# Another order for the work up to the first maximum, block-diagonal matrices from packed entries, and other quads for the feed-forward quarters

## The chip, the cores and the metric

One core of a Trainium2 chip runs the whole program, in one launch. The metric is the device time in microseconds (us). Five engines work side by side, each in its own order of instructions: TensorE (PE, its weight loads PEld), VectorE (DVE), ScalarE (ACT), GpSimd (POOL) and SyncE (SP, which issues DMAs). They meet at semaphores alone.

## What is computed

Two transformer layers on 8 batch rows of 1024 tokens with 256 features, in fp32. With xn the normalized x, each layer is x + attention(xn) + feed-forward(xn):

```python
x = L0_attn_encodings                                   # (8, 1024, 256)
xn = _layernorm(x, axis=-1)
x = x + _L0_attn_ref(xn, ...) + _L0_ffn_ref(xn, ...)    # causal attention, 16 heads; one of 8 experts per token
xn = _layernorm(x, axis=-1)
x = x + _L1_attn_ref(xn, ...) + _L1_ffn_ref(xn, ...)    # attention without a mask; up, butterfly, gelu, butterfly, down
```

A butterfly over 1024 features is ten stages, each of which mixes pairs with 2x2 matrices. Stages 0 to 6 mix within 128 features, so that together they are eight 128x128 blocks on a diagonal; stages 7 to 9 mix across the blocks. Both butterflies are linear, so they can be multiplied into the matrices W_exp and W_con once.

## The kernel before

A **block** is one layer of one batch row; there are 16, in the order L0 b0, L0 b1, L1 b0, L0 b2, L1 b1 and so on, and L1 b6, L1 b7 last. A block has four **quads** (periods) of four heads, so there are 64 quads. For a quad, `qk` makes queries and keys (2 halves), `qk_rest` splits each into three bf16 parts (ACT, DVE and POOL one after another, over the single buffers `rest` and `part`), `stack` copies the parts with 12 DMAs into `qstack` and `kstack`, and a second product follows in two passes. The first pass (`max`, L933) multiplies and DVE takes row maxima (L1250); `max_join` and `max_turn` put them, through three small DMAs, into three more rows of `qstack`, against rows of ones in `kstack`. The second pass is `score` (L901), exp on ACT (L1106), a causal mask on POOL (L1658, layer 0), the product with the values (L920) and `heads`.

Around these lie the fillers, all on two banks (`FILLS`): layer norm with its turns, the router with its ranks, a `scatter` of the tokens to their experts in DRAM (eight indirect DMAs from POOL), 15 expert tiles per layer-0 block, `gather` and `combine`, the metric of a layer-1 block (`met1`, `met2`), and its feed-forward in four quarters (`ffn_stages`: ffn1 L1045, gelu, ffn2 L1055).

The order on every engine is static. `stages()` (L511) gives each piece a due time in units of quads, in nine streams; `spread` lays a list evenly over a stretch. `Desk.run` (L461) then walks through them with a table of costs (`PE_COST`, `AFTER`, `LANDING`): of the PE pieces that could start now it takes the one due first, and of the others any that is ready, however early. Each engine's program goes through that one list and waits on semaphores; an instruction that waits holds up all behind it on its engine.

The start, in that list: load, layer norm, turns and the POOL addition `ln_bias` of block 0, router, ranks and scatter; queries and keys of quad 0; load of block 1, values; queries and keys of quad 1; the first pass of quad 0. POOL makes constants first (L1621), the rows of ones of the three `kstack` at the end of them, and DVE waits for all of these before its first stage (L1238). SP issues all weights before any stage (L789 to L812).

The butterflies of the weights are folded in over the first four and a half quads (`up_stages` L189, `down_stages` L197). The eight blocks of 128x128 start as identities in `normT`; for each of 7 stages and each half, SP loads 512 KB of entries, spread over the partitions, and DVE (up, L1575 to L1579) or POOL (down, L1739 to L1743) does four multiplications and two additions on 128x256. PE then multiplies the blocks into the weights (`fold`, L1077), and `high` does stages 7 to 9 on ACT and DVE.

## Time and profile before

| | us |
|---|---|
| median of 3 runs | 4379.8 |
| lowest and highest | 4377.31 and 4386.19 |
| the profiled execution: its own time | 4397.9 |
| the profiled execution: its span | 4396.2 |
| PE busy | 4036.5 (92%) |
| DVE busy | 2955.8 (67%) |
| ACT busy | 2351.4 (53%) |
| POOL busy | 830.8 (19%) |

Times in the rows are microseconds from the start of the span, unless marked ns. A line's number is that of the kernel before. The engine named behind an arrow is what ended the idle time. A quad is given here by the stretch between the first scores of two neighbours.

### The profile page before, as it was taken

The page shows a single profiled execution, that of the slowest core. Times are in us where ns is not written, and L with a number is a line of the kernel's source. Part 1 is how long each engine was busy: PE and PEld are TensorE (multiplying, and loading weights), DVE is VectorE, ACT ScalarE, POOL GpSimd, SP SyncE. Part 2 cuts the span into 40 slices and gives each one's busy share as a digit, 9 for nine tenths or more (in the row PEclk, how much of TensorE's full clock was granted, in tenths as well). Part 3 has the DMA queues.
Part 4 walks back from the last instruction along what each step waited for, and adds up shares of the span by engine and source line. Part 5 has one row for each costly group of instructions (what it writes and reads, how often), then busy time and mean ns, then how long its engine had stood idle before and what let it go on. Part 6 is the DMA issues. An engine that isn't in the chain of part 4 may idle for free.

```text
span 4396.2 us, 60337 instructions
## 1 busy us (share of the span) xinstructions
PE 4036.5 (92%) x21728; PEld 1894.8 (43%) x21728; DVE 2955.8 (67%) x6255; ACT 2351.4 (53%) x4437; POOL 830.8 (19%) x921
## 2 busy tenths in 40 slices
PE   5788999989999899998899989999889998999997
PEld 3333544335443444434444344443444344444442
DVE  5786567765776657776577656776567765776773
ACT  1345455544556445564455654556446654555665
POOL 4442211212110121202211022121211112110000
PEclk8799999999999999999999999999999999999999
DMA  6453232342213422333223332133223333211210
GB/s 178 105 136 64 74 68 42 66 91 56 30 43 71 86 37 39 57 68 77 36 39 51 69 74 38 35 56 75 69 32 49 61 76 66 28 36 15 32 23 10
DMA packets 173690, 259.63 MB, mean 59 GB/s; under 512 B 32592, under 2 KB 98384, under 8 KB 172112
## 3 DMA queue, kind: packets, MB, share of 16 engines
q1 hardware_dynamic: 167248, 238.98, 28.9%
q0 software_dynamic: 6144, 16.79, 1.5%
q8 instruction: 173, 2.83, 0.3%
q14 instruction: 125, 1.02, 0.1%
HBM read 108.60 MB, written 44.83 MB: 35 GB/s over the span
## 4 chain that ended last, share of the span: by engine, by line
PE 70%; DVE 10%; DMA 7%; issue 5%; POOL 3%; SPq 3%; ACT 2%; POOLq 0%; DVEq 0%; ACTq 0%
PE pv L920 15%; PE score L901 14%; PE max L933 12%; PE fill L1055 5%; DVE maxes L1250 5%; PE fill L992 4%; PE fill L1045 4%; PE fill L1021 2%; PE fill L1029 2%; PE fill L981 2%; PE fill L1037 2%; ACT prob L1106 2%; DMA moved<-sorted_y,place 2%; DMA x_tile<-sorted_x 1%; PE fill L1000 1%
## 5 line engine op out<-in xcount | busy, mean ns | idle before, releaser
L1106 ACT ACTIVATE prob<-score 128x512 f32<-128x512 f32 (+3 forms) x3584 | 1844.1, 552 | 1420.5 <-PE score L901 1402.9
L1250 DVE TENSOR_REDUCE maxes<-max 128x1 f32<-128x512 f32 (+3 forms) x3584 | 2049.1, 625 | 615.1 <-PE max L933 395.3
L933 PE MATMUL max<-kstack,qstack 96*128 96x512 bf16 (+3 forms) x3584 | 1140.2, 365 | 194.1 <-DVE maxes L1250 178.7
L901 PE MATMUL score<-qstack,kstack 99*128 99x512 bf16 (+3 forms) x3584 | 1195.6, 365 | 40.6 <-ACT prob L1106 30.3
L920 PE MATMUL pv<-prob,values 128*17 128x512 f32 (+3 forms) x7168 | 882.4, 565 | 33.4 <-POOL prob L1658 31.2
L901 PEld LDWEIGHTS score<-qstack,kstack 99*128 99x128 bf16 x3584 | 333.5, 98 | 807.5 <-ACT prob L1106 558.9
L933 PEld LDWEIGHTS max<-kstack,qstack 96*128 96x128 bf16 x3584 | 347.2, 99 | 704.6 <-DVE maxes L1250 441.6
L1658 POOL TENSOR_SCALAR_AFFINE_SELECT prob<-prob 128x512 f32<-128x512 f32 x256 | 166.3, 650 | 1109.0 <-ACT prob L1106 1107.9
L1055 PE MATMUL fill<-wcon,hid 128*128 128x256 f32 x1024 | 272.0, 398 | 0.0
L920 PEld LDWEIGHTS pv<-prob,values 128*17 128x17 f32 x7168 | 119.6, 96 | 340.8 <-issue 246.3
L1045 PE MATMUL fill<-normT,wexp 128*128 128x256 f32 x1024 | 257.9, 381 | 8.3 <-DVE rest L1479 8.3
L1672 POOL TENSOR_SCALAR part<-rest 128x512 bf16<-128x512 f32 x128 | 80.1, 626 | 866.7 <-DVE rest L1491 861.1
L936 PE MATMUL max<-causal,ident_bf 128*128 128x128 bf16 x1024 | 225.9, 226 | 0.0
L1055 PEld LDWEIGHTS fill<-wcon,hid 128*128 128x128 f32 x1024 | 201.8, 199 | 50.2 <-issue 10.2
L1045 PEld LDWEIGHTS fill<-normT,wexp 128*128 128x128 f32 x1024 | 188.8, 190 | 50.1 <-issue 12.6
L1668 POOL TENSOR_TENSOR rest<-rest,part 128x512 f32<-128x512 f32 x64 | 74.2, 1159 | 564.9 <-DVE part L1498 564.9
L1674 POOL TENSOR_TENSOR part<-rest,part 128x512 bf16<-128x512 f32 x128 | 148.6, 1161 | 10.7
L992 PE MATMUL fill<-srcT,w0qk 128*128 128x512 f32 x256 | 142.1, 645 | 2.5 <-DVE rest L1491 1.0
L981 PE MATMUL fill<-w_tile,xT_tile 128*128 128x256 f32 x480 | 136.2, 409 | 0.0
L992 PE MATMUL fill<-srcT,w1qk 128*128 128x512 f32 x256 | 130.6, 606 | 1.5 <-DVE hid L1550 1.4
L936 PEld LDWEIGHTS max<-causal,ident_bf 128*128 128x128 bf16 x1024 | 102.5, 100 | 60.1 <-issue 7.9
L1029 PE MATMUL fill<-normT,wm 128*128 128x512 f32 x256 | 120.0, 599 | 0.0
(185 smaller groups left out, 3337.1 us busy)
## 6 DMA issues: line engine op xcount, KB each, us to landing
qstack<-part SPq DMA_DIRECT2D x384, 128.0 KB, 6.1
kstack<-part SPq DMA_DIRECT2D x384, 128.0 KB, 6.5
w_tile<-in_expert_w SPq DMA_DIRECT2D x120, 384.0 KB, 3.1
x_tile<-sorted_x SPq DMA_DIRECT2D x120, 128.0 KB, 3.1
sorted_y<-y_tile SPq DMA_DIRECT2D x120, 128.0 KB, 1.7
acc<-in_x SPq DMA_DIRECT2D x8, 1024.0 KB, 5.5
x_scratch<-acc SPq DMA_DIRECT2D x32, 256.0 KB, 2.0
acc<-x_scratch SPq DMA_DIRECT2D x8, 1024.0 KB, 4.8
```

What stands on the lines that cost most here:

```text
L901: pe.matmul(c.score[n_score % N_SCORE][:, c0:HALF], c.kstack[slot][0:SROWS + MROWS, j, kt * P:(kt + 1) * P], c.qstack[slot][0:SROWS + MROW ...
L920: m = pe.matmul(c.pv[32 * j:32 * j + VC, c0:HALF], c.values[bi % 2][:, kt, QH * quad + j, :], c.prob[o.rank["score", (n, hq, kt, 3)] // QH ...
L933: m = pe.matmul(bank[:, 0:width], c.qstack[slot][0:SROWS, j, t * P:(t + 1) * P], c.kstack[slot][0:SROWS, j, half * HALF:half * HALF + widt ...
L936: m = pe.matmul(bank[:, width - P:width], c.ident_bf[:], c.causal[:], start=False, stop=True)
L981: m = pe.matmul(bank[:, 0:D], c.xT_tile[:, k, :], c.w_tile[:, k, :], start=(k == 0), stop=(k == KC - 1))
L992: m = pe.matmul(bank[:], c.wqk[L][:, i, quad, :], c.srcT[bi % 2][:, i, half * HALF:(half + 1) * HALF], start=(i == 0), stop=last)
L1029: m = pe.matmul(bank[:], c.wm1[:, i, mt * P:(mt + 1) * P], c.normT[:, i, half * HALF:(half + 1) * HALF], start=(i == 0), stop=last)
L1045: m = pe.matmul(bank[:, i * QUARTER:(i + 1) * QUARTER], c.wexp[:, k, (2 * hp + i) * P:(2 * hp + i + 1) * P], c.normT[:, k, q * QUARTER:(q ...
L1055: m = pe.matmul(bank[:, half * D:(half + 1) * D], c.ffn_hidden()[:, ht, half * P:(half + 1) * P], c.wcon[:, ht, :], start=(ht == 0), stop= ...
L1106: act.activation(c.prob[step_ % 2][:, j, c0:HALF], c.score[n_score % N_SCORE][:, c0:HALF], ACT.Exp, scale=SCALE).then_inc(s["act_exp"], 1)
L1250: dve.tensor_reduce(c.maxes[n % 2][:, half, j, t:t + 1], c.max[n_max % N_MAX][:, 0:width], AX, ALU.max, negate=True).then_inc(s["dve_max"], 1)
L1658: pool.affine_select(out=view, in_=view, compare_op=ALU.is_ge, fill=0.0, base=0, pattern=[[0, QH], [1, P]], channel_multiplier=-1).then_in ...
```

## The change

- **The start.** In the list, the queries and keys of quad 0 come right behind the turns; then load of block 1, router and ranks, values, and only then scatter and `ln_bias` of block 0; then queries and keys of quad 1. ACT instead of POOL writes the rows of ones, and first of all it does one exp on `logit`. DVE waits for the constants, the first weights and that exp at the router and not before its first stage. For quad 0 alone, ACT issues the six DMAs of `kstack` and SP those of `qstack`. The first `heads` of each layer-0 block waits for that block's scatter.
- **The matrices.** `fly` is one stage per chain on DVE. The host repeats entries of the weights into `fly_up` and `fly_down` (128 x 2032 each, by indexing); SP loads `fly_up` and also W_exp with the first weights, and `fly_down` into the same place when the up chain is made. Six multiplications on 32, 64, ... 1024 columns make the blocks' entries. POOL has no `fly` left. `high` of the down chain comes behind the load, and its temporary is another half of `hid`.
- **The feed-forward.** Before, the quarters of a layer-1 block are due in quads 2 and 3 of the layer-0 block ahead of it and in its own quads 0 and 1. After, they are due in quad 3 ahead of it and in its own quads 0, 2 and 3; block 14 keeps its old places, and the last block goes from (14, quad 2), (14, quad 3), (15, 0), (15, 1) to (14, 3), (15, 0), (15, 2), (15, 3). The metric is due over n+0.4 to n+1.2 instead of to n+1.0. Expert tiles have a stream of their own, and those of quad 1 of a layer-0 block are due over all of it, not its first half.

```diff
@@ up_stages, down_stages, costs
+FLY_AT = [HT * (2 ** (k + 1) - 2) for k in range(LOW + 1)]
-    out = [("bcon", ())] + [("high", (DOWN, st, g)) for st in range(HIGH) for g in range(2)]
-    out += [("fly", (UP, k, half)) for k in range(LOW) for half in range(2)]
-    out += [("fold_bias", ()), ("high_bias", ()), ("up_load", ())] + [("fold", (UP, b2)) for b2 in range(4)]
+    out = [("bcon", ()), ("fly", (UP,)), ("fold_bias", ()), ("high_bias", ())] + [("fold", (UP, b2)) for b2 in range(4)]
...
-    return [("fly", (DOWN, k, half)) for k in range(LOW) for half in range(2)] + [("fold", (DOWN, b2)) for b2 in range(4)]
+    out = [("down_load", ())] + [("high", (DOWN, st, g)) for st in range(HIGH) for g in range(2)]
+    return out + [("fly", (DOWN,))] + [("fold", (DOWN, b2)) for b2 in range(4)]
...
+    "load": [("sp", 0.1)], ..., "down_load": [("sp", 0.7)], "fly": [("dve", 3.9)],
-        return [("dve", 3.3)] if args[0] == UP else [("pool", 4.9)]
@@ stages
-    chain += spread([("load", (0,))] + norm_a(0) + norm_b(0) + router_stages(0), -2.0, -1.3)
-    ahead += spread(qk_stages(0), -1.3, -1.0)
-    chain += spread([("load", (1,))] + four("values", 0), -1.0, -0.3)
-    ahead += spread(qk_stages(1), -1.0, -0.5)
+    chain += spread([("load", (0,))] + norm_a(0) + [x for x in norm_b(0) if x[0] != "ln_bias"], -2.0, -1.7)
+    ahead += spread(qk_stages(0), -1.7, -1.4)
+    chain += spread([("load", (1,))] + router_stages(0)[:-1] + four("values", 0) + [("scatter", (0,)), ("ln_bias", (0,))], -1.3, -0.5)
+    ahead += spread(qk_stages(1), -1.2, -0.5)
...
-        if q in (2, 3) and more:
-            parts = ffn_stages(nb, q - 2) if layer_of(nb) == 1 else expert_stages(nb, 4 * (q - 2), 4 * (q - 1)) if bi else []
-        if q == 0:
-            parts = ffn_stages(bi, 2) + (ffn_stages(bi, 3) if pair else []) if layer_of(bi) == 1 else expert_stages(bi, 8, 12) if bi > 1 else []
-        if q == 1 and not pair:
-            parts = ffn_stages(bi, 3) if layer_of(bi) == 1 else expert_stages(bi, 12, NTILE) if bi > 1 else []
+        if more and layer_of(nb) == 1:
+            if q == 1:
+                metric += spread(metric_stages(nb), n + 0.4, n + 1.2)
+            if nb == NBL - 2 and q >= 2:
+                bulk += spread(ffn_stages(nb, q - 2), n + 0.2 * (3 - q), n + 1)
+            elif q == 3:
+                bulk += spread(ffn_stages(nb, 0), n, n + 1)
+        if layer_of(bi) == 1:
+            if pair:
+                bulk += spread(ffn_stages(bi, 2) + ffn_stages(bi, 3), n, n + 1) if q == 0 else []
+            elif q != 1:
+                bulk += spread(ffn_stages(bi, max(q, 1)), n, n + (0.9 if q == 3 else 1))
...
+        elif layer_of(bi) == 0 and q <= 1:
+            tiles += spread(expert_stages(bi, 8 + 4 * q, min(12 + 4 * q, NTILE)), n, n + 1)
+        elif more and layer_of(nb) == 0 and q >= 2:
+            tiles += spread(expert_stages(nb, 4 * (q - 2), 4 * (q - 1)), n + (0.25 if q == 2 else 0), n + 1)
@@ sync_program
-    for half in range(2):
-        fly_load(UP, 0, half)
-        fly_load(DOWN, 0, half)
+    for dst, src in ((c.fly_w, a["fly_up"]), (c.bexp[:], a["b_exp"]), (c.high_w[:], a["high"]), (c.wcon[:], a["wcon"]),
+                     (c.up, a["wexpT"])):
+        sp.dma_start(dst, src).then_inc(s["weights_fly"], 16)
...
-                sp.dma_start(c.kstack[slot][rows, :, :], c.part[pk][k0:k0 + 64, :]).then_inc(s[f"stack_in{slot}"], 16)
+                if n:
+                    sp.dma_start(c.kstack[slot][rows, :, :], c.part[pk][k0:k0 + 64, :]).then_inc(s[f"stack_in{slot}"], 16)
...
+        elif kind == "down_load":
+            sp.wait_ge(s["dve_fly"], o.after("dve_fly", "fly", UP))
+            sp.dma_start(c.fly_w, a["fly_down"]).then_inc(s["weights_down"], 16)
@@ scalar_program
+    act.wait_ge(s["pool_const"], POOL_CONSTS)
+    act.activation(c.logit[:, 0, :], c.power[:, 0, :], ACT.Exp).then_inc(s["act_warm"], 1)
+    for x in c.kstack:
+        act.copy(x[SROWS:SROWS + MROWS, :, :]..., c.ones[SROWS:SROWS + MROWS, :]...).then_inc(s["act_ones"], 1)
...
+        elif kind == "stack" and args == (0,):
+            act.wait_ge(s["pool_lo"], o.after("pool_lo", "qk_rest", 0, 1))
+            for r, pk in enumerate(K_ORDER):
+                act.dma_start(c.kstack[0][r * BLK:(r + 1) * BLK, :, :], c.part[pk][64:P, :]).then_inc(s["stack_in0"], 16)
@@ vector_program
-    dve.wait_ge(s["pool_const"], POOL_CONSTS)
-    dve.wait_ge(s["weights_first"], 16 * FIRST_WEIGHTS)
...
+            if bi == 0:
+                dve.wait_ge(s["pool_const"], POOL_CONSTS)
+                dve.wait_ge(s["weights_first"], 16 * FIRST_WEIGHTS)
+                dve.wait_ge(s["act_warm"], 1)
...
+            if layer(n) == 0 and (quad, hq) == (0, 0):
+                dve.wait_ge(s["scattered"], 16 * TT * (L0_BLOCKS.index(bi) + 1))
...
+        elif kind == "fly":
+            chain, = args
...
+            for k in range(1, LOW):
+                w = c.fly_w[:, FLY_AT[k]:FLY_AT[k + 1]]
+                to = c.fly_rows[chain] if k == LOW - 1 else c.fly_t[chain][:, k % 2 * HALF:k % 2 * HALF + HT * 2 ** (k + 1)]
+                if k > 1:
+                    dve.wait_ge(s["dve_fly"], had + k - 1)
+                dve.tensor_tensor(to..., w..., packed...to_broadcast(...), ALU.mult).then_inc(s["dve_fly"], 1)
+                packed = to.rearrange("p (h m) -> p h m", h=HT)
@@ gpsimd_program
-    pool.memset(c.kstack[0][SROWS:SROWS + MROWS, :, :], 1.0).then_inc(s["pool_const"], 1)
...
-        elif kind == "fly" and args[0] == DOWN:
...
```

## Rows read from the trace of the kernel before

**Rows 1.** Stretches: us, PE, PEld, DVE, ACT, POOL busy, PEclk, DMA share, GB/s.

```profile
0.00:66.40 66.40, 27.72 (x90) 20.31 (x91) 25.97 (x85) 5.05 (x8) 30.68 (x56) 0.92 0.80 233
66.40:107.40 41.00, 33.65 (x130) 15.02 (x131) 31.81 (x73) 4.47 (x8) 12.38 (x14) 0.75 0.47 88
107.40:368.50 261.10, 208.72 (x1183) 98.43 (x1184) 201.31 (x457) 124.21 (x280) 108.67 (x138) 0.86 0.48 109
```

**Rows 2.** The same for quads 17, 18, 19, 22, 61, 62 and 63.

```profile
1239.90:1320.00 80.10, 79.72 (x416) 40.07 (x416) 60.73 (x132) 44.70 (x77) 21.73 (x18) 0.96 0.19 34
1320.00:1379.80 59.80, 57.07 (x301) 19.35 (x300) 45.09 (x83) 38.58 (x72) 5.33 (x6) 0.97 0.37 69
1379.80:1433.10 53.30, 52.58 (x322) 19.76 (x323) 32.54 (x72) 38.16 (x72) 3.55 (x4) 1.00 0.38 68
1556.90:1645.20 88.30, 79.10 (x390) 43.80 (x389) 43.19 (x81) 36.24 (x68) 21.66 (x25) 0.94 0.21 33
4210.30:4273.40 63.10, 61.72 (x328) 25.10 (x328) 49.27 (x88) 41.17 (x70) 3.63 (x4) 1.00 0.25 34
4273.40:4323.30 49.90, 48.09 (x258) 13.16 (x257) 38.52 (x68) 36.02 (x67) 0.00 (x0) 1.00 0.01 1
4323.30:4396.20 72.90, 49.21 (x260) 16.17 (x260) 13.43 (x38) 38.93 (x72) 2.80 (x4) 0.97 0.04 15
```

**Rows 3.** Groups on PE, quads 0 to 3: busy, mean ns, idle before and its end.

```profile
L933 PE MATMUL max<-kstack,qstack 96*128 96x512 bf16 (+1 forms) x208 | 65.5, 359 | 21.3 <-DVE maxes L1250 20.7
L920 PE MATMUL pv<-prob,values 128*17 128x512 f32 (+3 forms) x376 | 44.0, 543 | 12.9 <-POOL prob L1658 12.8
```

**Rows 4.** A DVE wait in quad 21: start, duration, instruction, idle before it.

```profile
1512.34 2.71 DVE L1282 BATCH_NORM_STATS2 stats<-acc 128x6 f32<-128x256 f32 x8 [8.20 <-DMA acc<-x_scratch]
```

**Rows 5.** Instructions of the start in order of time.

```profile
11.80 3.51 POOL L1645 MEMSET kstack<- 3x4096 bf16 x1
15.37 0.41 DVE L1282 BATCH_NORM_STATS2 stats<-acc 128x6 f32<-128x256 f32 x1 [13.45 <-issue]
...
21.67 1.94 PE L944 MATMUL fill<-ident,tok 128*128 128x128 f32 x8 [21.67 <-DVE tok L1300]
...
25.93 0.59 ACT L1122 COPY srcT<-fill 128x512 f32<-128x512 f32 x1 [0.72 <-PE fill L944]
27.51 3.75 PE L992 MATMUL fill<-srcT,w0qk 128*128 128x512 f32 x4 [0.77 <-ACT srcT L1122]
31.06 6.83 PE L963 MATMUL fill<-rw,srcT 128*128 128x8 f32 x32
...
48.16 9.44 PE L954 MATMUL fill<-w0v,srcT 128*128 128x256 f32 x32 [2.56 <-DVE rest L1491]
48.90 1.15 POOL L1674 TENSOR_TENSOR part<-rest,part 128x512 bf16<-128x512 f32 x1
...
57.56 0.60 SPq L823 DMA_DIRECT2D kstack<-part  x1
...
66.40 0.29 PE L933 MATMUL max<-kstack,qstack 96*128 96x128 bf16 x1 [8.80 <-DMA kstack<-part]
```

**Rows 6.** Loads of blocks 0 and 1 (tile acc, start to 32 us).

```profile
DMA to landing us min/median/max: 5.7/8.0/10.3
```

**Rows 7.** Two stretches of the start, columns as in rows 1.

```profile
36.00:40.00 4.00, 3.03 (x11) 2.42 (x12) 2.04 (x4) 0.00 (x0) 1.24 (x1) 1.00 0.76 251
...
52.00:56.00 4.00, 4.00 (x18) 3.43 (x18) 1.45 (x4) 0.00 (x0) 3.04 (x3) 0.90 1.07 135
```

**Rows 8.** Instructions on tile normT alone (the butterflies), columns as in rows 1.

```profile
107.40:315.10 207.70, 1.92 (x16) 1.86 (x16) 43.89 (x85) 0.00 (x0) 53.47 (x73) 0.84 0.50 120
```

**Rows 9.** A DVE operation on 512 columns, from the end.

```profile
4380.79 0.69 DVE L1541 TENSOR_TENSOR acc<-moved,acc 128x512 f32<-128x512 f32 x1 [0.82 <-POOL moved L1723]
```

**Rows 10.** The two groups of the feed-forward, whole span, columns as in rows 3.

```profile
L1055 PE MATMUL fill<-wcon,hid 128*128 128x256 f32 x1024 | 272.0, 398 | 0.0
L1045 PE MATMUL fill<-normT,wexp 128*128 128x256 f32 x1024 | 257.9, 381 | 8.3 <-DVE rest L1479 8.3
```

More of the change, by code:

```diff
@@ L270, in needs @@
     if kind == "heads":
-        return [("product", (*args, key_tiles(*args) - 1))]
+        out = [("product", (*args, key_tiles(*args) - 1))]
+        return out + ([("scatter", (a // NQ,))] if layer(a) == 0 and a % NQ == 0 else [])
     if kind == "max":
@@ L605 @@
 }
-FLY_LANES = ("dve", "pool")
 class Order:
@@ L1777, in qk_cols, with fly_factors @@
         return np.stack(pick, -2)
+    def fly_factors(w, chain):
+        i, out = np.arange(P), []
+        for k in range(LOW):
+            stage = k if chain == UP else LOW - 1 - k
+            z, m = 2 ** stage, np.arange(2 ** k)
+            block, bit, low = P // 2 * np.arange(HT), i >> stage & 1, i % z
+            if chain == UP:
+                pair = block[None, :, None] + (i // (2 * z) * z)[:, None, None] + m[None, None, :]
+                out.append(w[stage][pair, :, bit[:, None, None]].transpose(0, 1, 3, 2).reshape(P, -1))
+            else:
+                pair = block[None, :, None] + (m * z)[None, None, :] + low[:, None, None]
+                out.append(w[stage][pair, bit[:, None, None], :].reshape(P, -1))
+        return np.concatenate(out, 1)
     w0 = g["L0_attn_attn_W"].reshape(D, H, 3, HS)
```

152 lines of the change are left out of this document (46 added, 106 removed).

## The prediction

> **What bounds the kernel now.** I read the span in stretches first: the start up to the first maximum, from there to the first score, the first four quads. The chain of waits says which engine ends a wait, but the stretches say where PE does nothing, and that is what a change of order can win. Up to 66.4 us PE is busy for 27.7 us; to the first score at 107.4 us for 33.7 of 41.0; in quads 0 to 3 for 208.7 of 261.1, with DVE at 201.3 beside it [rows 1]. Later the quads are PE's: quad 17 has 0.4 us without PE, quads 18 and 19 2.7 and 0.7, quad 22, a third quad of layer 0, 9.2 [rows 2]. So there are three regions. In the start a chain through several engines and DMAs sets the time. In the first quads PE mostly waits for DVE (20.7 us in front of `max`) and for POOL's mask (12.8 us) [rows 3]. From then on it is PE's own work, with some long waits in layer-0 blocks where DVE stands in front of a DMA, such as 8.2 us for the load of the next block [rows 4].
>
> **The start.** Now: the data of block 0 is issued at 0.8 us and the faster of the two loads lands 5.7 us after its issue [rows 6], yet DVE's first statistics come at 15.37 us, when POOL's last memset of `kstack` is over (11.80 + 3.51) [rows 5]. The change takes the three memsets off POOL and the wait off DVE, so I put the statistics at 6.5 us. The first turns follow 6.3 us behind (21.67 - 15.37 [rows 5]), at 12.8 us. Here ACT becomes late. Its constants were before the memsets, so they are ready at about 11.8 - 2 x 3.55 = 4.7 us; then come the exp with its table load, which so leaves the path, and three copies of 4096 columns. No row has one: POOL needs 3.51 us for the same rows, and ACT's 0.59 us for 512 columns [rows 5] would be 4.7 us for eight times as many. I take 3.7, nearer to POOL's since a fixed part of each ACT instruction is paid once and not eight times; ACT is free at 17 us (15 to 20). The copies of the turns, ready to go at 13.9 us, wait 3 us and end at about 20 us, against 27.5 us now, where PE's next work starts (27.51 [rows 5]). That is 7.5 us.
>
> Then queries and keys of quad 0 run without the router between their halves: two times 3.75 us on PE [rows 5]. Behind the first half come ACT (0.7), DVE (0.7) and POOL (0.6 + 1.2), and POOL is no longer in `ln_bias`; the second half's DVE step waits for POOL's last part, at about 27 us, and its own last part is out at 31 us, against 48.90 + 1.15 = 50.05 us [rows 5]: 19 us earlier.
>
> Now the 12 copies of `stack`. From 50.05 to 66.40 us they take 16.3 us, of which SP's 12 issues are 8.1 us (to 57.56 + 0.60 [rows 5]). Two queues save half of that. But the copies now meet the weights: at 36 to 40 us the DMA engines are still 76% busy with them, and while the copies ran, at 52 to 56 us, beside the first scatters, the share was 1.07 [rows 7]. The load of block 1 (1 MB) now stands behind the copies, which ends the weights about 3 us earlier, at some 37 us. The ends are 31 + 12.3 = 43.3 us (issue alone) and 37 + 14 = 51 us (the copies only start when the weights end). I take 45.5: `kstack` has a queue of its own and need not wait for the weights. The first maximum is then **21 us earlier** (15 to 23).
>
> The Trainium skill says that DMAs issued from SP and ACT run on the same 16 engines and interleave, so that a second issuer saves only the sequencer's issue time (DMA: Bandwidth & Descriptors, Issuing engines are not separate DMA queues). The share of 1.07 agrees; by a halved transfer the sum would have the first maximum at 39 us, by the rule at 43.
>
> PE's fillers in that gap, the router (6.83) and the values (9.44), are 16.3 us [rows 5] between 27.5 and 45.5 us: hidden, with 1.7 us over; if the copies land at 43 they become the bound. From the first maximum to the first score I keep the 41.0 us [rows 1]. The scatter is now behind the values, so about two expert tiles leave this stretch for quad 0; what they free here they cost there. The POOL `ln_bias` moves into this stretch; its cover is that the reductions read PSUM, and without that cover it costs its own 4.5 us.
>
> **The butterflies.** In quads 0 to 2 they hold DVE for 43.9 us and POOL for 53.5 [rows 8]. The new ones are six products of 32 to 1024 columns, 2016 in all, for each chain: by 0.69 us for 512 [rows 9] at least 2.7 us, at most 4.8 (1.38 for 1024, 0.69 for each of the others); I take 3.9, the cost list's own number and inside these. DVE loses 44 - 8 = 36 of 201 us. What PE gains of that is bounded by nothing and by its waits: 52.4 us without PE in these quads [rows 1], of which 20.7 are for DVE in front of `max`; POOL's 12.8 [rows 3] are mostly behind the scatter, which stays. I take 18 of the DVE waits and a few us for a clock that was 0.86: **20 us** (0 to 40). SP loses 28 loads of 512 KB, 24 of them behind a wait for DVE or POOL, and gains two of 1 MB. What DVE newly waits for is `fly_down`, 1 MB that SP issues after the up chain; a load of that size took 5.7 to 10.3 us [rows 6]. It stands in the list behind that load's landing, but if SP is held up, DVE and every maximum behind it wait for it; up to 8 us, inside the 0 to 40.
>
> **The feed-forward.** A quarter is (272.0 + 257.9) / 32 = 16.6 us of PE [rows 10]. In six pairs of blocks one quarter leaves quad 2 of layer 0 and one leaves quad 1 of layer 1; one each arrives in quads 2 and 3 of layer 1. What an added quarter costs I take from two neighbours that differ by it: 63.1 (quad 61) - 49.9 (quad 62) = 13.2 us [rows 2]. Quad 18 gets 13; quad 19, with 0.7 us left, 15. From quad 22 goes 15. From quad 17 goes less: DVE has 60.7 us there [rows 2], 57 after the move, and no quad in the rows runs DVE at over 0.8, so I take it from 80 to 69, minus 11. Sum +2 per pair, and 0 to +4 within what I can tell: call it +2 for all, since spreading also thins the crowd in quad 22 (-10 to +25 over six pairs).
>
> The Trainium skill says that matmul busy time is a bad measure of how near TensorE is to its limit, because matmuls are pipelined (Trainium Kernel Development and Optimization, Performance Expectations). The 13.2 us beside 16.6 agree; by full busy time the pair would lose 7 us more, by the rule nothing.
>
> At the end, quad 58 and quad 61 lose 13 each, 62 gains 13, and 63 gains less: it has no maxima, and 23.7 of its 72.9 us are without PE [rows 2], partly the tail. I take +5, with gelu on an ACT that sets its pace: **-8 us** (-13 to 0).
>
> **Sum.** -21 - 20 + 2 - 8 = -47 us of the profiled execution's 4397.9 us, which is 18.1 above the median. On the median of 4379.8: **4333 us**.
>
> **Rivals.**
> *Stalls dissolve.* The long waits in layer-0 blocks come from DMAs that meet; quad 22 loses 9.2 us so [rows 2]. With the quarter gone the gathers may miss the copies: -7 in six blocks, 4333 - 42 = 4291. For it: nothing in the list models that meeting. Against: the load that costs 8.2 us [rows 4] keeps its place. 0.17.
> *Only the start gains.* The first quads stay long, because the scatter, a clock of 0.86 and ACT's pace replace DVE: 4333 + 20 = 4353. 0.18.
> *The moved quarters cost (slower).* In quads 18 and 19 they cost their full 16.6 each, and quads 17 and 22 give back only 11 and 10, since DVE and DMAs set their ends: +12 per pair, 6 x 12 - 2 = +70, 4403. It decides from +8.5 per pair on. For it: DVE's 60.7 us in quad 17. Against: the 13.2 us of quads 61 and 62. 0.10.
> *The list does not follow the due times*, since any filler that fits is taken early: quarters stay about where they were; +6, which is inside the forecast.
>
> **Numbers.** The forecast has 0.50 (4310 to 4352); the three rivals 0.45; the rest, in which the gains just cancel, 0.05. A measurement of this kernel tells 0.2%, 9 us, from no change. Faster 0.50 + 0.17 + 0.18 = 0.85, same 0.05, slower 0.10. The range, 4288 to 4374, leaves out the slower rival, half of the cancelled case and the far ends.
>
> **What would show it.** First statistics at 6 to 7 us; first maximum at 43 to 51; first score near 86; quads 0 to 3 in about 240 us with fewer DVE waits before `max`; quads 17 and 22 near 69 and 73 us, 18 and 19 near 73 and 68. It is wrong if the first maximum is later than 55 us, or if a pair of blocks (quads 16 to 23) is more than 8 us off its present time.

## The result, and the profile after

The median of four runs is 4270.4 us (4269.3 to 4271.5), against 4383.0 us (4377.3 to 4386.7) for four of the kernel before on the same chip: a ratio of 0.9744, interval 0.9727 to 0.9761. That is 112.6 us, where 47 on the median of before were forecast; the time lies 18 us below the range. The profiled execution after took 4269.6 us (span 4267.8), 128.4 us less than the profiled span before. A sum of stretches of the two traces shows where:

| stretch | before | after | difference | forecast |
|---|---|---|---|---|
| to the first score | 107.3 | 88.3 | -19.0 | -21 |
| quads 0 to 3 | 261.2 | 222.0 | -39.2 | -20 |
| quads 4 to 15 | 801.5 | 800.9 | -0.6 | 0 and a sixth of the +2 |
| quads 16 to 55 | 2658.3 | 2596.8 | -61.5 | the rest of the +2 |
| quads 56 to 63 | 567.9 | 559.8 | -8.1 | -8 |

The profiled execution of before stands 15 us above its median, and part of that lies in the middle: e2 to e4 below, which leave the middle as it was, have 2641.4 to 2651.0 us there, so that its gain is rather 45 to 61 us.

The start and the end came out as priced. The first quads gained twice the term, and the steady middle, where nothing was expected, gave nearly half of the whole. These are the stretches of after, in the columns of [rows 1]: the start to the first maximum, to the first score, quads 0 to 3, and quads 16 to 55.

```profile
0.00:49.80 49.80, 23.52 (x86) 16.60 (x86) 16.22 (x67) 15.98 (x12) 8.59 (x45) 0.88 0.95 291
49.80:88.30 38.50, 31.66 (x115) 13.42 (x116) 30.83 (x68) 2.06 (x3) 15.98 (x13) 0.63 0.49 83
88.30:310.30 222.00, 196.99 (x1185) 93.87 (x1184) 162.10 (x400) 124.91 (x284) 50.33 (x59) 0.91 0.38 72
1111.20:3708.00 2596.80, 2457.53 (x13566) 1159.59 (x13567) 1790.51 (x3813) 1449.78 (x2737) 470.22 (x496) 0.98 0.31 57
```

The same view of the kernel before for quads 16 to 55, which had no row until now:

```profile
1170.00:3828.30 2658.30, 2488.49 (x13540) 1171.87 (x13541) 1805.61 (x3810) 1453.15 (x2735) 470.35 (x495) 0.96 0.30 55
```

PE does the same matmuls in both (some records are missing from either trace). Of the 61.5 us, 30.5 are time without PE (169.8 to 139.3, span less busy) and 31.0 are PE's own busy time, at a granted clock of 0.98 instead of 0.96. So the gain has two halves: shorter waits, and the same work at a higher clock. Which wait it is stands in the groups on PE over these quads, before and then after: the idle time in front of `max` for DVE fell by 36.1 us, from 116.0 to 79.9, more than PE's idle time as a whole. By quads the gain is not even: the five quads like 22, third quads of layer 0, lose 117 us in all, and the other 35 gain 55, since the work that left had to go somewhere.

```profile
L933 PE MATMUL max<-kstack,qstack 96*128 96x512 bf16 (+1 forms) x2240 | 709.8, 364 | 117.5 <-DVE maxes L1250 116.0
```

```profile
L922 PE MATMUL max<-kstack,qstack 96*128 96x512 bf16 (+3 forms) x2238 | 696.6, 361 | 83.2 <-DVE maxes L1235 79.9
```

**Where that wait was.** In quad 22 before, at 88.3 us the longest of [rows 2], DVE stands before a `combine`, and PE's `max` behind it. First DVE, POOL's gather and the last of SP's stack copies, then PE, all from the timeline (start, duration, instruction, idle before it):

```profile
1610.82 0.88 DVE L1468 SCALAR_TENSOR_TENSOR acc<-moved,gates,acc 128x256 f32<-128x256 f32 x2 [7.93 <-DMA moved<-sorted_y,place]
...
1601.25 0.95 POOL L1713 DMA_INDIRECT moved<-sorted_y,place  x1 [4.70 <-issue]
...
1601.11 0.60 SPq L823 DMA_DIRECT2D kstack<-part  x1
...
1612.36 0.50 PE L933 MATMUL max<-kstack,qstack 96*128 96x384 bf16 x1 [6.81 <-DVE maxes L1250]
```

The gather was issued while the twelve stack copies (1594.00 to 1601.71) went out. Two stretches around it, in the columns of [rows 1], show the second half of the price: PE does nothing from 1606 to 1609 us at a granted clock of 1.00, and from 1609 to 1616 us the clock is 0.52, that is, almost wholly at the lower of its two levels (1.2 instead of 2.4 GHz).

```profile
1606.00:1609.00 3.00, 0.00 (x0) 0.00 (x0) 0.00 (x0) 0.18 (x1) 0.00 (x0) 1.00 1.17 122
1609.00:1616.00 7.00, 3.64 (x14) 2.40 (x14) 2.87 (x6) 0.60 (x1) 0.00 (x0) 0.52 0.05 8
```

After, a gather still stands beside the stack copies of that quad, which go out from 1545.64 us on; but DVE has maxima to take meanwhile, and waits 2.85 us:

```profile
1552.27 0.95 POOL L1699 DMA_INDIRECT moved<-sorted_y,place  x1 [0.31 <-issue]
...
1561.92 0.88 DVE L1457 SCALAR_TENSOR_TENSOR acc<-moved,gates,acc 128x256 f32<-128x256 f32 x2 [2.85 <-DMA moved<-sorted_y,place]
```

From the end of the gather's issue to its `combine` it is 8.7 us in after (1553.22 to 1561.92) and 8.6 before (1602.20 to 1610.82). The transfer has not become faster; what went is that DVE stands idle for it.

Quads 17, 18, 19, 22 and 61 to 63 of after, against [rows 2]:

```profile
1185.80:1268.90 83.10, 76.41 (x377) 31.34 (x376) 56.44 (x121) 40.60 (x74) 19.01 (x16) 0.88 0.22 39
1268.90:1330.50 61.60, 61.25 (x333) 26.01 (x332) 43.99 (x80) 42.47 (x73) 3.55 (x4) 1.00 0.29 48
1330.50:1386.60 56.10, 55.16 (x334) 21.34 (x332) 33.92 (x75) 37.47 (x71) 3.55 (x4) 1.00 0.40 76
1517.90:1581.70 63.80, 61.41 (x337) 31.98 (x334) 36.30 (x75) 32.64 (x62) 18.17 (x21) 1.00 0.28 45
4076.90:4145.60 68.70, 67.89 (x359) 31.05 (x357) 51.75 (x97) 41.55 (x71) 4.33 (x5) 1.00 0.22 31
4145.60:4195.30 49.70, 47.78 (x258) 13.20 (x257) 37.73 (x67) 36.25 (x67) 0.00 (x0) 1.00 0.01 1
4195.30:4267.80 72.50, 49.18 (x260) 16.12 (x260) 13.42 (x38) 38.87 (x72) 2.80 (x4) 0.97 0.04 15
```

Three things are to be seen. Quad 22 has its clock at 1.00 and is 24.5 us shorter, with 53 matmuls less (337 against 390). And the moved quarters are not where they are due: a quarter is 64 matmuls (2048 of `ffn1` and `ffn2` in 32), but quad 18 has 32 more than before (333 against 301) and quad 19 has 12 more; quad 61 even grew, from 63.1 to 68.7 us, where 13 less were forecast. And quad 17 has a clock of 0.88 with hardly a long wait; what that is shows under e16.

### The profile page after: what moved, and what is told of

It reads as the page before. It is cut to its first block, busy times and chain, and to the rows that moved or that the text cites. A ratio compares the mean times of both kernels' runs of the same rounds, so it can differ in the third digit from the quotient of the medians.

```text
span 4267.8 us, 60113 instructions
## 1 busy us (share of the span) xinstructions
PE 3980.9 (93%) x21728; PEld 1869.0 (44%) x21728; DVE 2895.3 (68%) x6182; ACT 2356.8 (55%) x4441; POOL 755.3 (18%) x832
## 3 DMA queue, kind: packets, MB, share of 16 engines
q1 hardware_dynamic: 152272, 225.60, 28.8%
## 4 chain that ended last, share of the span: by engine, by line
PE 70%; DVE 9%; issue 6%; DMA 6%; ACT 4%; POOL 3%; SPq 3%; POOLq 0%; DVEq 0%; ACTq 0%
PE pv L909 16%; PE score L890 14%; PE max L922 11%; DVE maxes L1235 5%; PE fill L1044 4%; PE fill L1034 4%; PE fill L981 4%; PE fill L1010 2%; PE fill L1018 2%; PE fill L1026 2%; PE fill L970 2%; ACT prob L1100 2%; PE fill L943 2%; DMA x_tile<-sorted_x 1%; SPq L813 1%
## 5 line engine op out<-in xcount | busy, mean ns | idle before, releaser
L922 PE MATMUL max<-kstack,qstack 96*128 96x512 bf16 (+3 forms) x3584 | 1128.5, 365 | 135.0 <-DVE maxes L1235 117.1
L890 PE MATMUL score<-qstack,kstack 99*128 99x512 bf16 (+3 forms) x3584 | 1182.8, 363 | 47.8 <-ACT prob L1100 39.0
L1044 PE MATMUL fill<-wcon,hid 128*128 128x256 f32 x1024 | 263.1, 382 | 5.8 <-ACT hid L1171 5.8
L1044 PEld LDWEIGHTS fill<-wcon,hid 128*128 128x128 f32 x1024 | 191.0, 191 | 48.2 <-issue 7.1
```

Of the source, the lines that this page charges most:

```text
L890: pe.matmul(c.score[n_score % N_SCORE][:, c0:HALF], c.kstack[slot][0:SROWS + MROWS, j, kt * P:(kt + 1) * P], c.qstack[slot][0:SROWS + MROW ...
L922: m = pe.matmul(bank[:, 0:width], c.qstack[slot][0:SROWS, j, t * P:(t + 1) * P], c.kstack[slot][0:SROWS, j, half * HALF:half * HALF + widt ...
L1044: m = pe.matmul(bank[:, half * D:(half + 1) * D], c.ffn_hidden()[:, ht, half * P:(half + 1) * P], c.wcon[:, ht, :], start=(ht == 0), stop= ...
```

## The experiments

Sixteen kernels ran, in four groups, each beside the kernel before. The table has the ratio to it with its interval, and from the trace the stretches of quads 0 to 3 and 16 to 55, PE's time without work in the latter (span less busy), its clock, and the idle time in front of `max`.

| kernel | ratio | quads 0-3 | quads 16-55 | no PE | clock | before `max` |
|---|---|---|---|---|---|---|
| before | 1 | 261.2 | 2658.3 | 169.8 | 0.96 | 117.5 |
| after | 0.9744 (0.9727-0.9761) | 222.0 | 2596.8 | 139.3 | 0.98 | 83.2 |
| e1 | 0.9838 (0.9821-0.9854) | 256.7 | 2596.4 | 137.1 | 0.98 | 80.9 |
| e2 | 0.9885 (0.9868-0.9901) | 221.8 | 2651.0 | 169.7 | 0.97 | |
| e3 | 0.9991 (0.9981-1.0000) | 265.5 | 2641.4 | 166.5 | 0.97 | |
| e4 | 0.9928 (0.9908-0.9948) | 215.9 | 2650.2 | 167.7 | 0.97 | |
| e5 | 0.9837 (0.9819-0.9856) | 258.3 | 2597.4 | 133.5 | 0.98 | 80.1 |
| e6 | 0.9828 (0.9808-0.9848) | 258.4 | 2597.0 | 132.9 | 0.97 | 85.9 |
| e7 | 0.9918 (0.9900-0.9937) | 256.4 | 2619.9 | 145.6 | 0.97 | 91.5 |
| e8 | 0.9763 (0.9740-0.9786) | 227.8 | 2601.1 | 139.5 | 0.98 | |
| e9 | 0.9681 (0.9658-0.9703) | 222.6 | 2559.8 | 106.8 | 0.99 | 43.7 |
| e10 | 0.9970 (0.9958-0.9981) | 259.6 | 2628.4 | 155.1 | 0.98 | 64.2 |
| e13 | 0.9778 (0.9755-0.9800) | 223.2 | 2622.9 | 150.1 | 0.97 | 94.1 |
| e14 | 0.9802 (0.9781-0.9822) | 222.4 | 2614.6 | 129.8 | 0.97 | 73.6 |
| e15 | 0.9942 (0.9923-0.9961) | 252.8 | 2606.3 | 133.3 | 0.97 | 82.5 |
| e16 | 0.9909 (0.9886-0.9933) | 223.1 | 2650.7 | 152.4 | 0.96 | 92.6 |
| e17 | 0.9685 (0.9662-0.9708) | 224.3 | 2563.3 | 105.3 | 0.99 | 41.0 |
| e18 | 0.9879 (0.9856-0.9901) | 256.6 | 2606.7 | 146.6 | 0.98 | 71.6 |

### The parts alone (e1 to e4)

**e1**: the kernel before with the change's lines in `stages` for quarters, metric and expert tiles, and nothing else of it.

```diff
-            parts = ffn_stages(nb, q - 2) if layer_of(nb) == 1 else expert_stages(nb, 4 * (q - 2), 4 * (q - 1)) if bi else []
...
+                metric += spread(metric_stages(nb), n + 0.4, n + 1.2)
+                bulk += spread(ffn_stages(nb, 0), n, n + 1)
+                bulk += spread(ffn_stages(bi, max(q, 1)), n, n + (0.9 if q == 3 else 1))
+            tiles += spread(expert_stages(bi, 8 + 4 * q, min(12 + 4 * q, NTILE)), n, n + 1)
```

> The kernel before with the new due times of the feed-forward quarters, the metric and the expert tiles alone. Theory A (these due times give what the six pairs of blocks and the end gained, 62 and 8 us): 4383 - 70 = 4313 us, a pair such as quads 32 to 39 falls from 535 to about 516 us, and the start (first score at 107 us) and quads 0 to 3 (261 us) stay. Theory B (the pairs gained because the whole list was shifted by the other two parts, and the due times alone bring what was forecast, +2 and -8): 4377 us, the pair stays within 4 us of 535.

**e2**: the kernel after with the lines of e1 as they were before.

```diff
-                bulk += spread(ffn_stages(nb, 0), n, n + 1)
-                bulk += spread(ffn_stages(bi, max(q, 1)), n, n + (0.9 if q == 3 else 1))
...
+            parts = ffn_stages(nb, q - 2) if layer_of(nb) == 1 else expert_stages(nb, 4 * (q - 2), 4 * (q - 1)) if bi else []
```

**e3**: the kernel before with the change's start alone.

```diff
-    chain += spread([("load", (0,))] + norm_a(0) + norm_b(0) + router_stages(0), -2.0, -1.3)
-    ahead += spread(qk_stages(0), -1.3, -1.0)
+    chain += spread([("load", (0,))] + norm_a(0) + [x for x in norm_b(0) if x[0] != "ln_bias"], -2.0, -1.7)
+    ahead += spread(qk_stages(0), -1.7, -1.4)
...
+    for x in c.kstack:
+        act.copy(x[SROWS:SROWS + MROWS, :, :]..., c.ones[SROWS:SROWS + MROWS, :]...).then_inc(s["act_ones"], 1)
```

> The changed kernel with the old due times of the feed-forward quarters, the metric and the expert tiles. Theory A: the pairs are as before, 4270 + 70 = 4340 us, start and quads 0 to 3 as in the changed kernel (first score at 88 us, then 222 us). Theory B: 4270 + 6 = 4276 us.

> The kernel before with the new start alone (order up to the first maximum, rows of ones and copies of kstack on ACT, DVE's waits moved). If the parts add up: first score at 88 instead of 107 us, quads 0 to 3 still 261 us, pairs as before: 4383 - 19 = 4364 us. If the start wins only together with the lighter butterflies (they load DVE and the DMAs beside it): first score later than 95 us, 4372 us or more. If theory B holds, the pairs move as well, by more than 10 us in sum.

**e4**: the kernel before with the butterflies as products of packed entries on DVE alone, and the wait of the first `heads` for the scatter.

```diff
-    out += [("fly", (UP, k, half)) for k in range(LOW) for half in range(2)]
+    out = [("bcon", ()), ("fly", (UP,)), ("fold_bias", ()), ("high_bias", ())] + [("fold", (UP, b2)) for b2 in range(4)]
```

> The kernel before with the new butterfly matrices alone, and with the wait of the first heads for the scatter, which they need here. If they alone give what quads 0 to 3 gained (39 us): 4383 - 39 = 4344 us, and these quads take about 222 us. If half of that came from the new start (fewer tiles and less of POOL's work beside the first quads): 4383 - 20 = 4363 us.

Measured as ratios: -1.62%, -1.15%, -0.09% and -0.72%. e1 has the whole gain of quads 16 to 55 (2596.4 us) and e2 none of it, so the feed-forward part made it and not a longer reach of the other two. e3 reaches its first score at 90.7 us, 16.6 earlier, and gives that back: quads 0 to 3 take 4.3 us more, 4 to 7 another 6.7 and 8 to 15 5.9. DVE is busy for 210.5 us of its quads 0 to 3. With the butterflies off DVE and POOL the start keeps its gain: e2 is 14 us faster than e4 by the medians, and differs from it by the start alone. That DVE's load is why was not tried by itself. The executions that were profiled stand 5 us (e3) and 11 us (e4) below their kernels' medians, so the stretches may flatter these two by as much.

### Which line of the feed-forward part (e5 to e8)

**e5**: only the quarters at their new due quads, tiles and metric as before.

```diff
+                bulk += spread(ffn_stages(nb, 0), n, n + 1)
+                bulk += spread(ffn_stages(bi, max(q, 1)), n, n + (0.9 if q == 3 else 1))
...
+            metric += spread(metric_stages(nb), n + 0.4, n + 1.0)
+            tiles += spread(expert_stages(bi, 8 + 4 * q, min(12 + 4 * q, NTILE)), n, n + (0.5 if turn else 1.0))
```

**e6**: only tiles and metric as after, the quarters where they were.

```diff
-            parts = ffn_stages(nb, q - 2) if layer_of(nb) == 1 else expert_stages(nb, 4 * (q - 2), 4 * (q - 1)) if bi else []
+        if q in (2, 3) and more and layer_of(nb) == 1:
+            parts = ffn_stages(nb, q - 2)
...
+            metric += spread(metric_stages(nb), n + 0.4, n + 1.2)
+            tiles += spread(expert_stages(bi, 8 + 4 * q, min(12 + 4 * q, NTILE)), n, n + 1)
```

> The kernel before with only the quarters of the feed-forward due in the new quads; expert tiles keep their old due times and the metric its old end. The whole feed-forward part alone gave -71 us. In the planned order of this kernel the tiles keep their places and the gathers move with the bulk that leaves. Theory A (the pairs gain because the gathers no longer meet the stack copies in the third quad of layer 0): whatever part the gathers keep of the meeting decides; with the quarter gone from that quad I expect -40 to -70 us, and the wait of DVE in front of combine (7.8 us before) at 2 to 4 us. Theory B (the gain is the new stream and places of the expert tiles): 0 to -15 us. Theory C (the end alone gains, as the prediction had it): -8 us.

> The kernel before with only the new stream and due times of the expert tiles and the later end of the metric; the quarters keep their old quads. Theory A (gathers against stack copies): the gathers stay crowded by the quarter in the third quad of layer 0, so 0 to -20 us, and a wait of DVE in front of combine of over 5 us remains. Theory B (tiles and metric): -40 to -70 us. Theory C: 0.

**e7**: the kernel before, with the gathers held back.

```diff
-                    if kind in ("fly", "high", "bcon") and due > now + self.EARLY:
+                    if kind in ("fly", "high", "bcon", "gather") and due > now + self.EARLY:
...
-            tiles += spread(combine_stages(bi), n + 0.3, n + 1)
+            tiles += spread(combine_stages(bi), n + (0.6 if bi > 1 else 0.3), n + 1)
```

> The kernel before, quarters, tiles and metric untouched; only the gathers are held back (due from n+0.6 instead of n+0.3 of the third quad of layer 0, and not taken before they are due), so that in the planned order all four stand behind the stack copies instead of three ahead and one beside them. Theory A: the long wait of DVE in front of combine (7.8 us) falls to 2 to 4 us, the granted clock in that quad rises from 0.90 to over 0.95, the quad loses 7 to 20 us, and the whole -50 to -90 us. Theory B (the gain needs the quarter, or the tiles, to be elsewhere): -10 to +15 us, the clock there stays near 0.9. A third way: the combine is now late for what follows, and the same wait comes in front of the output of the block instead; then 0 to +20 us.

**e8**: the kernel after, with the matrices due sooner.

```diff
-M_END, Q_END, UP_END, DOWN_END = 0.88, 0.35, 4.5, 4.0
+M_END, Q_END, UP_END, DOWN_END = 0.88, 0.35, 3.2, 2.8
```

> The kernel after with the up and down chains of the matrices due by 3.2 and 2.8 quads instead of 4.5 and 4.0. The changed kernel makes the matrices in a few microseconds, but its quads 4 to 7 take 270.0 us against 265.8 before and 257.7 with the old matrices and the new quarters. If the late folds crowd quads 4 to 7 there, these fall to about 258 and quads 0 to 3 rise by less than 6: -6 to -12 us against the kernel after (about -0.15 to -0.3% of it). If quads 0 to 3 take up all of it: 0. If the feed-forward pieces that become ready are not what crowds there: 0 to +6.

e5 and e6 surprised: each alone gives all of the gain of quads 16 to 55 (2597.4 and 2597.0 us), and both together give no more. So neither the quarters nor the tiles are worth that for themselves; either one takes the same thing away. DVE's idle time in front of `combine` over the whole kernel, from the view of that one line, was 58.4 us in 12 waits before:

```profile
  DMA moved<-sorted_y,place: 58.4, 12
```

and is 34.8 in after, 22.1 in e5 and, below, 21.5 in e6:

```profile
  DMA moved<-sorted_y,place: 21.5, 10
```

e7 moves the gathers and no filler, and has 38.4 of the 61.5 us; its waits for gathers are still 43.3 us, and its whole gain of some 36 us is below the 50 expected at least. e8 missed: its quads 4 to 7 fall from 269.9 to 266.7 us, but quads 0 to 3 take 5.8 more and quads 8 to 15 9.0 more. Its ratio, 0.9763, is no better than that of after; the intervals overlap.

### The other long wait, and two figures of the list (e9 to e18)

The 8.20 us of [rows 4] are still there after, here in quad 37 as 8.58. SP issues the last store of the block before at 2487.19, behind twelve stack copies, and the load that needs it at 2496.14, 8.95 us later; then DVE waits for the load. From the timeline of after:

```profile
2487.19 0.59 SPq L839 DMA_DIRECT2D out<-acc  x1
...
2496.14 0.32 SPq L831 DMA_DIRECT2D acc<-x_scratch  x1
...
2501.00 2.71 DVE L1267 BATCH_NORM_STATS2 stats<-acc 128x6 f32<-128x256 f32 x8 [8.58 <-DMA acc<-x_scratch]
```

The list counts 3.0 us for a store's landing and 2.5 for a gather's. These runs change the two figures, or hold back the gathers, in either kernel. **e9**: after, store 11.0. **e10**: before, store 11.0. **e13**: after, gathers held back as in e7. **e14**: e9 and e13 together. **e15**: before, gather 9.0. **e16**: after, gather 9.0. **e17** and **e18**: both figures, in the kernel after and before.

```diff
-LANDING = {"load": 6.0, "store": 3.0, "stack": 6.0, "down_load": 7.0, "max_turn": 4.0, "scatter": 3.0, "gather": 2.5, "tile_in": 5.0,
+LANDING = {"load": 6.0, "store": 11.0, "stack": 6.0, "down_load": 7.0, "max_turn": 4.0, "scatter": 3.0, "gather": 9.0, "tile_in": 5.0,
```

> The kernel after with one figure of the list's cost table changed: the landing of a store from 3.0 to 11.0 us. In the trace of after DVE waits 8.58 us for a load of the next block behind such a store (its issue at 2487.19, the load's issue at 2496.14, 8.95 us later), in seven layer-0 blocks 51.4 us together, and the granted clock behind it falls to 0.5 for some 10 us each time. The list then puts these statistics 11 scores later, so the load has landed. Theory A (a wait of PE costs itself and the low clock behind it; any way out of the meeting of DMAs gains): DVE waits for x_scratch fall from 51 to under 15 us, the second quad of layer 0 goes from 73 to 62 to 67 us, and the whole -40 to -80 us against the kernel after. Theory B (what the feed-forward part won comes from its spread alone, and such waits are absorbed by other work): -5 to +10 us. A third way: the later statistics make the next block's layer norm late, and its turns wait: +10 to +40 us.

> The kernel before with the same one figure. Here it moves two things: the statistics 11 scores later, as above, and all four gathers of the third quad ahead of the stack copies (the fourth stood beside them). Theory A: both waits go, the quads 16 to 23 from 531 to about 510, the whole -80 to -150 us against the kernel before, as much as or more than the whole change under study, with nothing of the feed-forward moved. Theory B: 0 to -15 us, since the quarters still stand in the third quad.

> The kernel after with the gathers held back as in the earlier run (due from n+0.6, not before). Its gathers already pass the stack copies with waits of 2.2 us. Theory A: within 5 us of the kernel after, since there is no long wait left to take away. Theory B (later gathers are good by themselves): -20 us or more, as e7 gave the kernel before.

> The kernel after with the store's landing at 11.0 us and the gathers held back. In the list of the run with the landing alone the second gather comes right ahead of the stack copies, so that it may meet them again; here all four come behind. Theory A: as the run with the landing alone, or up to 15 us better where that one shows a long wait of DVE for a gather again; -40 to -90 us against the kernel after. Theory B: -5 to +10 us.

> The kernel before with one figure of the list's cost table changed: the landing of a gather from 2.5 to 9.0 us; nothing of the change under study. In the planned order the combinations come 5 to 15 scores behind their gathers. Theory A (the price is DVE's wait in front of the maxes and the low clock behind it): DVE's wait for gathers falls from 58 us to under 15, the five pairs of quads 16 to 55 from 2658 to 2595 to 2615 us, the whole -40 to -70 us. Theory B (the gain needs work moved out of the third quad): 0 to -15 us. A third way, from the run with later gathers in the kernel after: the last combination is now late, and the same wait appears in front of the output of the block; then -10 to +20 us.

> The kernel before with both landings, store 11.0 and gather 9.0 us. The third gather stands right beside the stack copies, its combination 9 scores later. Theory A: both long waits of DVE go, the five pairs from 2658 to 2555 to 2590 us, the whole -70 to -110 us, more than the quarters and the tiles together gave. If the meeting of the DMAs itself is the price, whoever waits: the five pairs stay near the 2628 us of the run with the store's landing alone. Theory B: the same, near 2628 us.

> The kernel after with the gather's landing at 9.0 us. DVE's waits for gathers there are 34.8 us in 15 waits of some 2.3 us, which PE mostly does not feel. Theory A: within 10 us of the kernel after either way, -0 to -10. Theory B: 0. Third way (the last combination is late): +10 to +25 us, as the later gathers gave.

> The kernel after with both landings, store 11.0 and gather 9.0 us. Theory A: as with the store's landing alone (0.9681 of the kernel before) or up to 15 us better, since its 44 us of waits for gathers go. Third way (the last combination late, as when both were held back, 0.9802): 10 to 50 us slower than with the store's landing alone.

**e15** is the cleanest: nothing of the change is in it, the quarters stay in the third quad, and DVE's line for `combine` has no wait for a gather left. Quads 16 to 55 take 2606.3 us, 52.0 of the 61.5, with the idle time before `max` at that of after. (The whole gains less, 0.58%, and less than the 40 us expected at least, as quads 8 to 15 take 28.8 us more there.) All of it lies in the five third quads of layer 0, each 78.0 us and before 88.3 to 89.4. Quad 22 of e15, against its row in [rows 2], has as many matmuls as before (394 and 390 in the traces) and is 10.3 us shorter: 7.2 us less without PE, 3.1 less of PE's busy time, and a clock of 1.00 for 0.94.

```profile
L933 PE MATMUL max<-kstack,qstack 96*128 96x512 bf16 (+1 forms) x2240 | 708.5, 363 | 82.5 <-DVE maxes L1250 81.4
...
1569.80:1647.80 78.00, 76.05 (x394) 42.49 (x392) 41.33 (x80) 36.43 (x69) 21.70 (x26) 1.00 0.24 37
```

**e9** is faster than both kernels: 4253.5 us, 0.9681 against 0.9744, and the intervals don't overlap. DVE's waits for the loads from `x_scratch` fell from 51.4 us to 9.5, and PE's before `max` from 83.2 to 43.7:

```profile
  DMA acc<-x_scratch: 9.5, 6
...
L922 PE MATMUL max<-kstack,qstack 96*128 96x512 bf16 (+3 forms) x2242 | 686.9, 360 | 43.7 <-DVE maxes L1235 39.6
```

Quads 16 to 55 gain 37.0 us, and quads 8 to 15 give back 14.9; the whole gains 0.65%, some 28 us, less than the 40 expected at least.

**e10** missed badly: -0.30% instead of -80 to -150 us. PE's wait before `max` fell by 53.3 us, as meant, but other waits grew, here for the expert tiles' loads (10.3 us before) and for the mask (10.5 before), and quads 4 to 7 take 12.4 us more. The groups:

```profile
L920 PE MATMUL pv<-prob,values 128*17 128x512 f32 (+3 forms) x4480 | 548.5, 562 | 27.9 <-POOL prob L1658 27.7
...
L975 PE MATMUL fill<-ident,x_tile 128*128 128x128 f32 x150 | 30.7, 287 | 25.1 <-DMA x_tile<-sorted_x 25.1
```

e18 has 26.8 us for the tiles, and so ends where e15 does in quads 16 to 55, above its band. It speaks against another reading, that the meeting of the DMAs is the price, whoever waits: in its quad 22 a gather's two DMAs are issued among the copies (at 1587.3 and 1588.6 us, the copies from 1586.5 to 1594.2), DVE has no wait for a gather left, and quads 16 to 55 take 21.7 us less than in e10. **e13** was to change nothing and cost 26.1 us there, 2.8 to 7.2 in each of the five pairs (the ratios of the whole, 0.9778 and 0.9744, have intervals that just overlap): the gathers now stand late, and a wait of DVE for one puts a new hole in front of `max` (94.1 us, from 83.2):

```profile
2609.51 0.88 DVE L1457 SCALAR_TENSOR_TENSOR acc<-moved,gates,acc 128x256 f32<-128x256 f32 x2 [4.45 <-DMA moved<-sorted_y,place]
```

The stretches around that row, from 2606 and from 2610.6 us on, repeat the pattern: PE busy for 0.41 of 4.6 us, then a clock of 0.57.

```profile
2606.00:2610.60 4.60, 0.41 (x3) 0.08 (x1) 1.09 (x3) 4.02 (x4) 0.00 (x0) 0.90 1.00 122
2610.60:2617.50 6.90, 6.32 (x25) 2.52 (x26) 3.50 (x9) 1.35 (x3) 3.22 (x4) 0.57 0.15 40
```

e16 missed too (+53.9 us in quads 16 to 55, most of it PE's own busy time at a clock of 0.96), e14 missed and loses 54.8 us of what e9 has there, and e17 equals e9.

The traces say where e16 loses it. DVE has no wait for a gather left there, PE has five waits of over 5 us as in after (39.1 and 42.0 us in all), and the second quads of layer 1 (17, 25, 33, 41 and 49) take 54.2 us more than in after. Quad 33 of e16, a stretch within it, a row of that stretch, and the same quad of after:

```profile
2267.00:2352.30 85.30, 78.35 (x377) 32.48 (x376) 57.09 (x122) 40.81 (x74) 19.01 (x16) 0.86 0.22 38
2308.00:2323.40 15.40, 10.64 (x21) 1.93 (x19) 14.95 (x38) 0.94 (x2) 6.36 (x7) 0.64 0.13 48
...
2315.57 7.78 PE L922 MATMUL max<-kstack,qstack 96*128 96x512 bf16 x13 [2.51 <-DVE maxes L1235]
...
2230.50:2305.20 74.70, 73.23 (x398) 35.40 (x397) 55.43 (x122) 40.10 (x74) 15.98 (x13) 0.98 0.24 44
```

For these 15 us PE has nothing but `max` to do and follows DVE, which is busy nearly all the time (14.95 us) with maxima and ranks; PE's longest wait is 2.51 us, and from 2312.3 us on the granted clock is 0.50 for 17 us. After has such a stretch in its quad 17 alone, e14 in all five. So this loss is not a wait for a DMA, but a first pass without fillers beside it.

**What follows.** Long waits of DVE for a DMA, in front of maxima that PE needs, hold up PE, and PE then works at the lower clock for some microseconds. e15 shows it by taking such a wait away with one figure changed, e13 by putting one in. Several edits can take it away: quarters, tiles, one figure, and in part the gathers. The order behind an edit moves as a whole, though, and each time something else may come up; that e9 wins and e16 loses could not have been told from the wait that was aimed at. Why the list left the first pass of e16 without fillers was not followed.

## Why the prediction was right and wrong

**The start** was right in every step but the copies. These rows of after answer to [rows 5]:

```profile
4.87 10.61 ACT L1085 COPY kstack<-ones 3x4096 bf16<-3x4096 bf16 x3
6.26 2.71 DVE L1267 BATCH_NORM_STATS2 stats<-acc 128x6 f32<-128x256 f32 x8 [4.27 <-DMA acc<-in_x]
12.58 1.94 PE L933 MATMUL fill<-ident,tok 128*128 128x128 f32 x8 [12.58 <-DVE tok L1285]
18.87 6.15 PE L981 MATMUL fill<-srcT,w0qk 128*128 128x512 f32 x8 [0.77 <-ACT srcT L1116]
28.91 10.68 SPq L813 DMA_DIRECT2D qstack<-part  x6
28.92 3.91 ACTq L1141 DMA_DIRECT2D kstack<-part  x6
...
49.85 0.29 PE L922 MATMUL max<-kstack,qstack 96*128 96x128 bf16 x1 [6.32 <-DMA qstack<-part]
```

Statistics at 6.26 (6.5 forecast), turns at 12.58 (12.8), three copies in 10.61 us (3.7 each taken), ACT free at 15.5 (17), queries and keys at 18.87 (20), the last part out at 28.9 (31). Only the copies of `stack` took longer: 20.9 us to the first maximum instead of 14.5, so that it came at 49.8 us, near the upper end of 43 to 51. The DMA share was 1.01 to 1.09 all the while, and one of SP's six issues took 7.50 us. The Trainium skill says that DMAs of several issuers share the same 16 engines, so that a second issuer saves the sequencer's time alone (DMA: Bandwidth & Descriptors, Issuing engines are not separate DMA queues). The trace agrees as far as it goes: ACT's six were out at 32.8 us, SP's at 39.6, and the first maximum still waited until 49.85. So the first maximum came 16.6 us earlier and not 21; the first score, 86 forecast, came at 88.3, since the stretch between them, kept at 41.0 in the forecast, took 38.5. That this gain needs the lighter DVE behind it (e3) was not in the prediction.

**The butterflies** were right in their mechanism and mis-sized. DVE lost 39.2 us (36 forecast) and the largest product takes 1.22 us (1.38 taken). But quads 0 to 3 gained 39.2 us, not 20. The term took 18 of the 20.7 us of DVE waits "and a few us for a clock that was 0.86". PE's waits in front of `max` and `pv` fell by 10.9 and 5.6 us:

```profile
L922 PE MATMUL max<-kstack,qstack 96*128 96x384 bf16 (+2 forms) x201 | 62.6, 360 | 10.4 <-DVE maxes L1235 9.6
...
L909 PE MATMUL pv<-prob,values 128*17 128x512 f32 (+3 forms) x376 | 41.4, 514 | 7.3 <-POOL prob L1644 7.2
```

All time without PE fell by 27.4 us (52.4 to 25.0), so 10.9 of it in other waits, and PE's busy time by 11.7, at a clock of 0.91. The few us for the clock were 12. That POOL's 58 us less shortened those other waits is likely, but no run parts POOL's load from DVE's. By e4 alone the quads give 45.3 us, above the bound of 40, which had been read as DVE's alone, and 9.2 of it go back in quads 4 to 7.

**The feed-forward** is the step that failed: "Sum +2 per pair ... call it +2 for all". It priced a quad as the sum of its matmuls and moved a quarter's 13 to 15 us from one quad to another. The list took the quarters early, so that quads 18 and 19 grew by 1.8 and 2.8 us and not by 13 and 15 (the rival that the list does not follow the due times, as to place). And six pairs gained 66 us (61.5 and 4.7 in quads 8 to 15). The pair named as the sign of being wrong, quads 16 to 23, is only 2.8 us off (530.6 to 527.8), as its other seven quads grew by nearly as much as quad 22 shrank (quad 17 took 83.1 us, where 69 were forecast, and quad 22 63.8, where 73 were); the four pairs behind it gained 12 to 20 us each, well beyond the 8 that had been named. The cause is the rival *Stalls dissolve*, which had 0.17, though not by the way that it named: the gather still meets the copies, and the stall dissolves because DVE has other work at that time. Its price of 7 us in six blocks, 42 in all, left out what a wait does to the clock behind it: e15 has 10.3 us in quad 22, of which 3.1 are PE's busy time. The argument against it was no argument: the load that costs 8.2 us did keep its place, but the gather's wait went. With that rival at its measured 66 us and the first quads at 39, the sum of the prediction would have been -134 us and 4246 us, 24 under the result; the differences are taken from a profiled execution that stands 15 to 18 us above the median.

The prediction read the low clock as a property of stretches (0.86 in quads 0 to 3, 0.94 in quad 22). In part it is the follow-up cost of single waits. In the trace's own record of the clock, quads 16 to 55 are at the lower level for 194.6 us before and 105.8 after. Of the 194.6, nine stretches with 92 us go with PE waits of over 6 us, eight with 38 us follow waits of 1.6 to 2.3 us, and eleven with 65 us begin where PE had waited for no more than 0.4 us at a time. After, five with 55 us go with the long waits that are left. So the long waits that went carry 38 of the 89 us. One of the eleven, from the kernel before, begins amid the router of the next block, whose 32 matmuls have 8 columns each; PE is busy all the time:

```profile
2326.98 4.56 PE L963 MATMUL fill<-rw,srcT 128*128 128x8 f32 x32
...
2326.00:2329.40 3.40, 3.40 (x30) 2.82 (x26) 1.42 (x3) 3.37 (x3) 3.40 (x1) 1.00 0.68 121
2329.40:2336.30 6.90, 6.90 (x23) 4.18 (x23) 3.75 (x8) 2.65 (x4) 0.66 (x1) 0.51 1.09 116
```

The Trainium skill counts half of the time spent at the lower level as lost (TensorE: Matmul & The Clock Gate, HAM oscillation). By the two times at that level this would be some 44 us in quads 16 to 55 (half of the 88.8 between them), an estimate by that page; PE's busy time fell by 31.0, and the measurement decides.

**The end** was right in its sum, -8.1 us for -8, but not in its places: quads 61 to 63 give +5.0 together, and the gain, 13.1 us, lies in the five ahead of them. That the number fits is luck.

## What to carry to other kernels

In a kernel whose order is fixed ahead, look for the instruction that waits for a DMA while others queue behind it on its engine, and price what it does to TensorE twice: the wait, and the low clock that follows. Look at the low clock by itself too, as not all of it follows a wait. When a move of work gains more than the work is worth, undo it in halves: where each half gives the whole, what was won is a wait that either breaks up. Then compare the landing times in the planner's table with the trace; one wrong figure was worth nearly as much here in quads 16 to 55 as the moves (52 of 61.5 us), though less in the whole.

## What the runs showed of the hardware that was not expected

- The granted clock fell behind waits of a few microseconds: after 6.81 us without PE to 0.52 for the next 7 us, after a 4.6 us stretch with 0.41 us of work to 0.57 for 6.9 us. It also fell without a wait: to 0.51 for 6.9 us amid 32 matmuls of 8 columns, and to the lower level for 17 us where PE had little but `max` to do, at DVE's pace (e16).
- A store issued right behind twelve copies of 128 KB let its follower go only 8.95 us after its issue, while all 32 stores of this kind (`out` from `acc`) have a median of 2.8 us from issue to landing in after.
- With the DMA share above 1, a single issue on SP's queue took 7.50 us, as against a median of 0.59 for the six.
